# An LSTM kernel with a residual: the order of its first loads, and x loaded with two neighbouring steps per partition

### What is the reference?

```python
xW = x @ Wx + b
c = 0; h = h0
for t in range(512):
    a = xW[t] + h @ Wh
    i, f, o = sigmoid(a[:256]), sigmoid(a[256:512]), sigmoid(a[512:768])
    g = tanh(a[768:])
    c = f * c + i * g
    h = o * tanh(c)
    hs[t] = h
out = x + hs
```

### What was edited?

On the queue of SyncE, x's second block is loaded right behind the first, then one piece of Wx; ScalarE's queue gets the other piece of Wx in the place of x's second block. Both blocks of x are loaded with rows 2p and 2p+1 on partition p, and the transposes write every second PSUM column, so that time is again in order. TensorE transposes the second block ahead of the first unit, with 46 small matmuls before and 20 behind it, whose output is overwritten, and clears unit (1,1) before the first unit, not before the third. VectorE instead of ScalarE starts z of G and O of unit (1,1). On ScalarE, the squares of x move from sweep 1 to sweep 7, those of Wh from sweeps 2 and 3 to the end, and low_H is made two turns earlier or at other turns. TensorE's squares for the error bound are ordered anew around the last transposes.

```diff
--- before.py
+++ after.py
@@ -50,6 +50,8 @@
 REST = {1: (1, 0, (G, O)), 2: (1, 0, (I, F)), 3: (0, 1, (G, O)), 4: (0, 1, (I, F)), 7: (1, 1, (G, O)), 8: (1, 1, (I, F))}
 
 ORDER = [G, O, I, F]
+
+WARM = [46, 20]
 BANK_ENDS = (O, F)
 
 LOW_FROM = 4
@@ -263,12 +265,17 @@
                                   skip_group_check=True)
         mm.then_inc(done, 1)
 
+    def pe_keep_warm(at, times):
+        for _ in range(times):
+            nc.tensor.matmul(at[:, 0:P], zeros[:, 0:P // 2].bitcast(BF16), zeros[:, 0:P // 2].bitcast(BF16),
+                             start=True, stop=True, skip_group_check=True)
+
     def pe_transpose_x(pe, b):
         pe.wait_ge(x_in[b], 16)
         for k in range(KD):
             for r in range(ROWS_B):
-                at = k * W + r * P
-                mm = nc.tensor.transpose(XT_BANK[b][:, at:at + P], x_rows[:, b * ROWS_B + r, k * P:(k + 1) * P],
+
+                mm = nc.tensor.transpose(XT_BANK[b][:, k * W + r:(k + 1) * W:ROWS_B], x_rows[:, b * ROWS_B + r, k * P:(k + 1) * P],
                                          ident[:, :])
         mm.then_inc(xT_made, 1)
 
@@ -341,12 +348,11 @@
                                   stop=i == len(blocks) - 1, skip_group_check=True)
         mm.then_inc(squared, 1)
 
-    def pe_change_squares(pe):
+    def pe_change_squares(pe, n, sweeps):
 
         pe.wait_ge(main.gate_done[1][0], gates_by(SWEEPS))
-        for n, sweeps in enumerate((range(LOW_TO + 1, SWEEPS - 2), [SWEEPS - 2])):
-            pe_gram(n, n == 0, [sent(m, c, slice(2 + r * P, 2 + (r + 1) * P)) for m in sweeps for c in range(C)
-                                for r in range(ROWS)])
+        pe_gram(n, n == 0, [sent(m, c, slice(2 + r * P, 2 + (r + 1) * P)) for m in sweeps for c in range(C)
+                            for r in range(ROWS)])
 
     def pe_wx_squares(pe):
 
@@ -634,7 +640,7 @@
     def load_x(eng, b):
         r0 = b * ROWS_B
         eng.dma_start(x_rows[:, r0:r0 + ROWS_B, :],
-                      x[b * W:(b + 1) * W, :].rearrange("(r p) d -> p r d", p=P)).then_inc(x_in[b], 16)
+                      x[b * W:(b + 1) * W, :].rearrange("(p r) d -> p r d", p=P)).then_inc(x_in[b], 16)
 
     def load_wh(eng, k):
         eng.dma_start(wh[:, k, :], Wh[k * P:(k + 1) * P, :]).then_inc(wh_in[k], 16)
@@ -642,9 +648,9 @@
     with es, nc.Block() as block:
         @block.sync
         def _(sp):
-            load_x(sp, 0)
-            for k in range(KD):
-                load_wx(sp, IF, k)
+            for b in range(BLOCKS):
+                load_x(sp, b)
+            load_wx(sp, IF, 0)
             load_wh(sp, 0)
             with nc.allow_non_contiguous_dma("the start state as a column"):
                 sp.dma_start(h0T[:, :], h0.rearrange("(k p) -> p k", p=P)).then_inc(h0_in, 16)
@@ -718,7 +724,7 @@
             act.dma_start(b_rows[:, :], b_in_dram.rearrange("(r n) -> r n", n=P)).then_inc(b_in, 16)
             for k in range(KD):
                 load_wx(act, OG, k)
-            load_x(act, 1)
+            load_wx(act, IF, 1)
 
             nc.scalar.activation(spare[:, :], nc.const_aps.tensor(0.0, [P, 1], F32), ACT.Sigmoid)
             load_wh(act, 1)
@@ -727,15 +733,14 @@
             act.wait_ge(bT_copied, 1)
             act.wait_ge(zeros_made, 1)
             act_start_z(act, *UNITS[2], [G, O, I, F])
+            act_x_high(act, 1)
+            act_xT(act, 1)
 
             turns = [(m, b, c) for m in range(SWEEPS) for b, c in UNITS]
             for now, following in zip([None] + turns, turns + [None]):
                 if following:
                     m, b, c = following
                     act_gates(act, main, m, b, c, m < CHEAP, m >= BY_TANH)
-                if following == turns[0]:
-                    act_x_high(act, 1)
-                    act_xT(act, 1)
                 if now:
                     m, b, c = now
                     act_tanh_cell(act, main, m, b, c, m < CHEAP, m >= BY_TANH)
@@ -743,18 +748,17 @@
                     act_out_gate(act, *following[1:])
                 if following and following[0] >= BY_TANH:
                     act_forget(act, main, *following)
-                if following == turns[1]:
-                    act_start_z(act, *UNITS[-1], [G, O])
-                if now in turns[4:6]:
-                    act_x_squares(act, turns.index(now) - 4)
-                if now in turns[8:10]:
-                    act_wh_squares(act, turns.index(now) - 8)
-                if now in turns[12:14]:
-                    act_wh_squares(act, 2 + turns.index(now) - 12)
-                if now and turns.index(now) - 2 in range(LOW_FROM * 4, LOW_FROM * 4 + 4):
-                    act_low_H(act, *turns[turns.index(now) - 2][1:])
-            for b in range(BLOCKS):
-                act_y(act, main, b)
+                if now and now[0] == LOW_FIRST[0] and now[2] == 0 or now and now[0] == LOW_FIRST[1] and now[2] == 1:
+                    act_low_H(act, *now[1:])
+                if now in [(CHEAP + 1, 0, 1), (CHEAP + 1, 1, 1)]:
+                    act_x_squares(act, now[1])
+                if following == turns[-1]:
+                    act_wh_squares(act, 0)
+            act_y(act, main, 0)
+            act_wh_squares(act, 1)
+            act_y(act, main, 1)
+            for n in range(2, 4):
+                act_wh_squares(act, n)
 
             act.wait_ge(main.flag_made, 1)
             with act.While(lambda: flag(act)):
@@ -781,6 +785,7 @@
             for half in (OG, IF):
                 for k in range(KD):
                     dve_wx_high(dve, half, k)
+            dve_start_z(dve, *UNITS[-1], [G, O])
 
             turns = [(m, b, c) for m in range(SWEEPS) for b, c in UNITS]
             dve_product(dve, main, *turns[0], True, False)
@@ -868,12 +873,14 @@
             nc.tensor.transpose(BT_BANK[:, 0:GATES * C], b_rows[:, :], ident[0:GATES * C, 0:GATES * C]).then_inc(bT_made, 1)
             pe_transpose_x(pe, 0)
             pe.wait_ge(bT_copied, 1)
+            pe.wait_ge(zeros_made, 1)
+            pe_keep_warm(XT_BANK[1], WARM[0])
+            pe_transpose_x(pe, 1)
+            pe.wait_ge(xT_copied, 1)
+            pe_keep_warm(XT_BANK[0], WARM[1])
+            pe.wait_ge(xT_copied, BLOCKS)
+            pe_clear_z(pe, *UNITS[-1], z_cleared)
             for b, c in UNITS:
-                if (b, c) == UNITS[1]:
-                    pe_transpose_x(pe, 1)
-                if (b, c) == UNITS[2]:
-                    pe.wait_ge(xT_copied, BLOCKS)
-                    pe_clear_z(pe, *UNITS[-1], z_cleared)
                 pe.wait_ge(x_high_made, b + 1)
                 pe.wait_ge(z_started[b][c], GATES)
                 for g in ORDER:
@@ -893,10 +900,11 @@
             pe_y(pe, main, SWEEPS, 0, 0)
             pe_sum_sent(pe, 1)
             pe_y(pe, main, SWEEPS, 0, 1)
-            pe_change_squares(pe)
+            pe_change_squares(pe, 0, range(LOW_TO + 1, SWEEPS - 2))
             pe_y(pe, main, SWEEPS, 1, 0)
+            pe_change_squares(pe, 1, [SWEEPS - 2])
+            pe_y(pe, main, SWEEPS, 1, 1)
             pe_wx_squares(pe)
-            pe_y(pe, main, SWEEPS, 1, 1)
             pe_flag(pe, main)
 
             pe.wait_ge(main.flag_made, 1)
```

### What did one profiled run look like?

The page is one execution under the profiler, slowest core; times in us unless marked ns, Lnnn a source line. Parts: engine busy times, 40 slices in busy tenths (PEclk is TensorE's granted clock), DMA queues, the critical chain, the costliest instruction groups (busy, mean ns, idle before and its releaser), DMA issues.

```text
span 114.0 us, 1992 instructions; the slowest of 8 cores (112.3 to 114.0 us)
## 1 busy us (share of the span) xinstructions
PE 85.0 (75%) x657; PEld 61.8 (54%) x658; DVE 99.9 (88%) x246; ACT 88.4 (78%) x224; POOL 4.5 (4%) x29
## 2 busy tenths in 40 slices
PE   5705974758996856998988888896679986769940
PEld 1303642435665635777766666675557764445830
DVE  0573379999999999869999999999999999998992
ACT  0671797769999887599997888986689999999520
POOL 7000430000000000000000000000000000000000
PEclk9999999999999997699999999999999999999996
DMA  2998100000000000000000000000000000000031
GB/s 82 211 316 270 43 0 0 0 3 9 0 0 0 0 0 6 0 0 0 0 0 6 0 3 0 0 0 0 3 6 0 0 0 0 6 0 0 0 127 60
DMA packets 2266, 3.27 MB, mean 29 GB/s; under 512 B 456, under 2 KB 1488, under 8 KB 2256
## 3 DMA queue, kind: packets, MB, share of 16 engines
q1 hardware_dynamic: 1536, 1.84, 6.3%
q10 hardware_dynamic: 720, 1.32, 3.3%
HBM read 2.63 MB, written 0.52 MB: 28 GB/s over the span
## 4 chain that ended last, share of the span: by engine, by line
DVE 48%; ACT 24%; issue 10%; PE 8%; DMA 7%; ACTq 1%; DVEq 0%
DVE cell L475 16%; DVE product L463 7%; DMA wx<-Wx 7%; ACT gates L393 6%; ACT gates L390 5%; DVE H L491 4%; DVE H_int L487 4%; PE Z L278 4%; ACT tanh_cell L414 3%; ACT gates L396 3%; ACT forget L409 3%; DVE delta L516 3%; PE Z L883 2%; ACT tanh L414 2%; PE Z L291 1%
## 5 line engine op out<-in xcount | busy, mean ns | idle before, releaser
L278 PE MATMUL Z<-delta,wh_round 128*128 128x256 f16 x352 | 46.9, 277 | 15.3 <-DVE delta L503 4.9
L278 PEld LDWEIGHTS Z<-delta,wh_round 128*128 128x128 f16 x352 | 32.2, 99 | 27.9 <-DVE delta L503 8.2
L390 ACT ACTIVATE gates<-Z 128x256 f32<-128x256 f32 (+1 forms) x52 | 20.2, 389 | 8.0 <-PE Z L278 4.8
L463 DVE TENSOR_TENSOR product<-gates 128x256 f16<-128x256 f16 (+1 forms) x40 | 13.6, 341 | 5.3 <-ACT gates L396 4.8
L396 ACT ACTIVATE gates<-Z 128x512 f16<-128x512 f32 x24 | 14.8, 616 | 0.5 <-PE Z L883 0.5
L475 DVE TENSOR_TENSOR_SCAN cell<-gates,cell,product 128x256 f32<-128x256 f16 (+1 forms) x20 | 14.9, 746 | 0.1
L414 ACT ACTIVATE tanh_cell<-cell 128x256 f32<-128x256 f32 x28 | 11.7, 419 | 3.7 <-DVE cell L475 3.3
L475 DVE TENSOR_TENSOR_SCAN cell<-gates,product 128x256 f32<-128x256 f16 (+1 forms) x20 | 13.7, 685 | 0.1
L414 ACT ACTIVATE tanh<-cell 128x256 f16<-128x256 f32 x24 | 10.3, 429 | 3.7 <-DVE cell L475 3.5
L399 ACT ACTIVATE gates<-Z 128x768 f32<-128x768 f32 x16 | 13.0, 812 | 0.0
L487 DVE SCALAR_TENSOR_TENSOR H_int<-gates,tanh 128x256 int16<-128x256 f16 x24 | 9.8, 410 | 0.0
(11 more groups left out here) (90 smaller groups left out, 120.7 us busy)
## 6 DMA issues: line engine op xcount, KB each, us to landing
wx<-Wx SPq DMA_DIRECT2D x2, 256.0 KB, 6.6
wx<-Wx ACTq DMA_DIRECT2D x2, 256.0 KB, 6.8
wh<-Wh SPq DMA_DIRECT2D x1, 512.0 KB, 8.9
wh<-Wh ACTq DMA_DIRECT2D x1, 512.0 KB, 10.1
x_rows<-x SPq DMA_DIRECT2D x1, 256.0 KB, 2.9
x_rows<-x ACTq DMA_DIRECT2D x1, 256.0 KB, 9.4
out<-y_rows SPq DMA_DIRECT2D x1, 256.0 KB, 2.6
out<-y_rows SPq DMA_DIRECT2D x2, 128.0 KB, 1.8
```

The source lines that it names most:

```text
L278: mm = nc.tensor.matmul(z_of(b, target, g), gate_w(w, k, g, target), moved, start=False, stop=True, skip_group_check=True)
L390: nc.scalar.activation(gate_of(tiles, b, c, G), z_of(b, c, G), ACT.Tanh, scale=DOWN).then_inc(s.gate_done[b][c], 1)
L463: nc.vector.tensor_tensor(out=made, in0=gate_of(tiles, b, c, I), in1=gate_of(tiles, b, c, G), op=ALU.mult).then_inc(s.product_made[b][c], 1)
```

### What were the times without the change?

| | us |
|---|---|
| median of 3 runs (116.22 to 117.09) | 116.28 |
| the profiled execution, its own time | 115.8 |
| its span on the slowest core (core 4) | 114.0 |
| spans of all cores | 112.3 to 114.0 |
| VectorE busy, ScalarE busy, TensorE matmul busy | 99.9, 88.4, 85.0 |
| x's first block: issued, first transpose | 0.72, 3.97 |
| the roundings of Wx to fp16 (VectorE, four pieces of 0.42) | 7.63; 9.19 to 10.29 |
| the second block's transposes (TensorE) | 11.67 to 12.79 |
| its two copies on ScalarE, 0.60 and 0.59 | 12.82 to 13.91 |
| clearing of unit (1,1)'s banks (TensorE) | 13.96, 0.60 |
| the flag is made | 112.34, 0.14 |

### Faster or slower?

The kernel now needs 2.4% more time.

The changed kernel took 119.32 us (median; 118.93 to 119.81), the kernel before 116.56 in the same comparison: ratio 1.024, interval 1.021 to 1.027. It is slower by 2.8 us, and the forecast was 115.6. All medians, ratios and intervals here leave out the executions in which one die ran slower than the other at a lower granted clock (up to four of eleven of a kernel).

What follows compares the result with a forecast made beforehand. VectorE, nearly gapless from 15 us, was taken as the bound, so its entry into that stretch decides the start's gain. 116.28 less 0.3 at the start and 0.4 in the sweeps gave 115.6 us, range 114.5 to 116.6.

Steps and rivals of the forecast that it cites:

- the sum: Whole kernel: 116.28 us less 0.3 at the start and 0.4 in ScalarE's sweeps, no cost at the end, giving 115.6.
- a gain of 0.4 us: ScalarE's sweeps 1 to 3: squares leave, VectorE has at most 0.25 us of gaps; with low_H's two turns, 0.4 gained.
- no cost: End: one square fits ScalarE's 0.93 us wait, the last two end near 110.8, ahead of the weighing at 111.20.
- a loss of 0.2: Start: small matmuls, transposes, copies and clearing delay the first unit to 12.1 us, putting unit (0,1)'s product at 15.2.
- a gain of 0.9: Start: if only the wait for the last piece of Wx decided, the sequence would end at 14.1 us.
- a gain of 0.3: Start: the value chosen between the 0.2 us loss and the 0.9 us gain.
- the moment that the forecast went by: Start: VectorE enters its nearly gapless stretch at unit (0,1)'s product, 14.98 us before; the change can win only there.
- The way to the other side: Start: 66 cold matmuls and strided PSUM writes delay the first unit 2 us, giving 117.6; slower overall had chance 0.10.
- an estimate of 4.6: Start: 46 half-width matmuls on TensorE, most of them cold, take some 4.6 us from 5.1 us.

### Why was the prediction wrong?

The forecast was 115.6 us, 1 us faster, and the kernel took 119.3, 2.8 us slower. Two steps failed: the sum had no term for how TensorE leaves the kernel, and it booked the work moved on ScalarE as a gain of 0.4 us, where it cost 1.1.

**The main cause is TensorE's branch over the loop at the end, which was not in the sum.** The forecast had "no cost" at the end, and looked there only at whether the moved squares were ready in time. All engines read a flag and jump over a loop that is not entered. Before, TensorE's jump took 0.35 us; in the changed kernel it took 2.4 to 2.9 us on seven of eight cores, and the fetch of its next instructions began only when the jump did. On the eighth core the fetch had begun 3.5 us earlier, and the jump took 0.46. Two opposite edits show that this costs the kernel 2.2 us and that the place in the instructions brings it. With 98 instructions fewer (the same columns in 17 wide matmuls instead of 66 small ones) the kernel took 117.15 us and the jump 0.35; with 20 instructions more, which only test a semaphore already set, directly ahead of TensorE's wait for the error bound, it took 117.07 and the jump 0.46, and the fetch began while TensorE was at the added instructions. By the section "Instruction fetch mechanics" of the page "Runtime: NRT & Kernel Launch" of the Trainium skill, instructions come in blocks of 16 KiB, and a taken branch whose target is outside the blocks at hand waits for a DMA. The trace agrees: six fetches of TensorE, 0.10 MB together, and the wait of over 2 us.

The reading that fits all runs has two conditions. The first is that the far side of the loop is not at hand. With 1,371 to 1,405 recorded instructions ahead of the jump (the kernel before, the changed one with 17 wide matmuls or with none) it took 0.35 us and the next fetch began after it; with 1,503 or 1,523 one fetch more was made, ahead of the jump or at its start. The second is that TensorE stands still, waiting for the error bound, just short of the place that starts this fetch: then the jump pays for it, and otherwise it takes 0.46 us. The 66 matmuls, each with a weight load, brought both. The second condition was on record before the 20 instructions were tried, with 117.1 us expected for them; the two conditions are still a reading, as no run varies one without the other and what starts a fetch was not measured.

That more instructions alone bring the long jump is not so: the kernel before with 132 more of them, in other places, made the jump in 0.46 us. It took 119.31 us for another reason, because they held up the first sweep by 3 us. Why one of eight cores with the same instructions fetched in time, and three of eight in the kernel with ScalarE's order put back, the runs do not show; the place seems to be within a few instructions of the border.

**The gain in ScalarE's sweeps was a loss.** The forecast took 0.4 us for the squares that leave the early sweeps and for low_H (a copy of the h of sweep 4, for the part of Wh that rounding left out). That step was of the right size: sweeps 1, 4 and 5 are shorter by 0.19, 0.20 and 0.11 us. What it left out is where the work went: the sweeps 6, 7 and 8 are longer by 0.59, 0.89 and 0.13 us. With ScalarE's order as before they take 6.63, 6.63 and 7.59 us again, and the kernel 117.64 instead of 119.32. The spacing of VectorE's scans divides the 1.61 us; no run separates the two. Low_H, which the forecast counted as relief because its pieces leave two turns, costs 1.28. It is made later than before and not earlier: two of its pieces are now made in sweep 6, so late that TensorE waited 1.13 us for one, and eight matmuls that had filled its free time before (they started at 61.81, now at 62.65 in a run that was 0.4 us ahead) moved onto the chain with the 16 behind them. The squares of x, 0.6 us each, cost 0.33 together, since ScalarE has 768-wide gates of 0.8 us in those sweeps and cannot take a square whole between two turns. ScalarE was busy for 84% of the stretch from 65 to 75 us before, which looked like room; who waits for the moved work says more.

**The start gained, and more than forecast.** The forecast put the first unit's matmuls at 12.1 us and the outcome between a loss of 0.2 and a gain of 0.9, with a gain of 0.3 as its choice. They began at 12.0 on the slowest core and at 11.6 in the mean of the cores; the last piece of Wx was rounded at 11.5 in the mean, where 10.9 had been forecast. The second unit's product on VectorE, the moment that the forecast went by, came 0.61 us earlier in the mean (14.55 for 15.16), and sweep 1 starts 0.54 us earlier. The forecast had the small matmuls as a delay alone and missed that they leave TensorE fast for the first sweep, 0.13 us for a matmul of 256 columns, against 0.23 for the first eight before. Without them sweep 1 starts at 23.52 us, later than before the change (23.20). So the new order of the loads alone gains nothing here, and the matmuls bring the gain. With ScalarE's order and the wide matmuls the whole comes to 115.86 us, 0.6% faster than before (interval 0.2% to 0.9%).

**The end was right but for the jump.** The squares of Wh fitted into ScalarE's wait and behind the last copies; from the last scan to the flag it is 6.22 us, as before. The way to the other side that was named, cold matmuls and strided PSUM writes holding up the first unit by 2 us, did not come about: the 46 matmuls took 4.97 us for an estimate of 4.6, and four strided transposes ahead of them took 1.11 us, as the packed ones did before.

The sum by the traces: 0.54 us gained at the start, 1.1 lost in the sweeps (1.61 less 0.50), 2.2 lost at the jump; 2.8 us, as measured. It leaves out a fall of the granted clock in sweep 4, which the slowest cores of both profiled executions had (7.46 us for sweep 4 before, 7.08 after). In the mean of the cores, where it is more frequent after the change, the spans grew by 3.4 us.

**One thing stays open.** In sweep 4 the granted clock fell on some cores to 0.76 of full in the stretch 43 to 50 us, that is to its lower level, 1.2 GHz, for a part of it, and the sweep took 7 us instead of 6. Core 5, with the fall, and core 4, without, of the changed kernel (the stretch and its length, busy time of TensorE's matmuls, its weight loads, VectorE, ScalarE and GpSimd, then the granted clock and the DMA):

```profile
43.00:50.00 7.00, 6.49 (x44) 5.18 (x45) 5.86 (x17) 5.46 (x16) 0.00 (x0) 0.76 0.00 0
```

```profile
43.00:50.00 7.00, 6.30 (x55) 5.14 (x56) 6.82 (x20) 6.59 (x19) 0.00 (x0) 1.00 0.00 0
```

In the profiled executions one core of eight had this fall before the change and five after it. With ScalarE's new order it was five with the 17 wide matmuls, five with the 20 instructions at the end and three without the small matmuls. With ScalarE's order put back it was one with the wide matmuls, but four with the small ones; with the 132 instructions in the kernel before it was none. That leans to ScalarE's new order, which packs sweep 4 more tightly (5.92 us for 6.12 where the clock stays up), but the four speak against it as the only cause, one execution of each kernel doesn't settle it, and no run isolated it.

### What carries over to other kernels?

Work that is taken out of one stage lands in another: cost it at the place where it lands, by who waits for whom there, not by the engine's busy share. Where a kernel ends in a branch, look at the time from the last instruction to the end of the span on every core; if it grows by some microseconds while nothing is busy, compare when the engine's instructions were fetched, and move the place with a few instructions before looking for a cause in the work itself. Adding instructions can lengthen as well as shorten such a jump: 132 matmuls and weight loads brought the long one here, and 20 more instructions took it away. An outlier core that does the same work in less time shows what the others wait for.

### What did the hardware show that was not expected?

- A branch that needs instructions not yet fetched cost 2.4 to 2.9 us on TensorE, against 0.35 to 0.46 us otherwise, for a fetch that itself took 0.9 to 1.2 us (the changed kernel's seven cores with the long jump).
- Twenty instructions that do no work made the kernel over 2.2 us faster (119.32 to 117.07 us).
- After 4.7 us of idling, the first eight matmuls of 256 columns took 0.23 us each with a granted clock of 1.00 in that stretch; directly after 66 small matmuls they took 0.13 us.
